# Six buffers for scattered rows, an earlier scatter, and three moved steps in a graph and expert kernel

## The edit

`m16` gets a sixth buffer, each buffer is a slice of its own, and the closing waits count the uses of each. GpSimd scatters a row tile four tiles behind the one whose root it has just taken, not five. ScalarE copies the transposes of tile n-2 before it normalizes tile n, not after. In the counting stage VectorE's split of the normalized rows and TensorE's transposes of them move one chunk later (from tile 2 on for the split). The first expert's three row groups are asked for by SyncE, ahead of its other transfers, and not by GpSimd.

```diff
-MR = 5
+MR = 6
-                m16 = BIG[:, 12800:23040].rearrange("p (s h d) -> p s h d", s=MR, h=2)
+                m16 = [BIG[:, at:at + 2048].rearrange("p (h d) -> p h d", h=2) for at in (12800, 14848, 16896, 18944, 20992, 36864)]
...
                         for j in range(NT):
                             root_of(pool, j, j, moments2, root2)
-                            if j >= 5:
-                                send(j - 5)
-                        for j in range(NT - 5, NT):
+                            if j >= 4:
+                                send(j - 4)
+                        for j in range(NT - 4, NT):
                             send(j)
...
                         for n in range(NT + 3):
+                            if 2 <= n < NT + 2:
+                                feature_hi(n - 2)
                             if n < NT:
                                 norm_row(n)
-                            if 2 <= n < NT + 2:
-                                feature_hi(n - 2)
...
-                                if u == 5:
+                                if u == 6:
                                     turn(t)
...
-                                if u == 4:
+                                if u == 5:
                                     split(t)
...
                     def _(sp):
+                        def rows_in():
+                            for i in range(3):
+                                sp.dma_start(g_row[0:UNIT, i, :].bitcast(F32), xs[i * UNIT:(i + 1) * UNIT, :]).then_inc(g0_in[i], 16)
+
+                        rows_in()
                         sp.dma_start(b1T[:, :, :], b1).then_inc(b1_in, 16)
                         weights(4)
...
                         def move():
-                            for i in range(3):
-                                rows_in(0, i)
                             bias(0)
                             bias(1)
...
-                            pe.wait_ge(g_in[i], 16 * (e + 1))
+                            if e:
+                                pe.wait_ge(g_in[i], 16 * e)
+                            else:
+                                pe.wait_ge(g0_in[i], 16)
```

More of the change, by code:

```diff
@@ L288, in _ @@
                             sp.wait_ge(m_lo, j + 1)
-                            sp.dma_start(rows[j * P:(j + 1) * P, :], m16[:, j % MR, :, :].rearrange("p h d -> p (h d)").bitcast(F32)).then_inc(stored[j % MR], 16)
+                            sp.dma_start(rows[j * P:(j + 1) * P, :], m16[j % MR][:, :, :].rearrange("p h d -> p (h d)").bitcast(F32)).then_inc(stored[j % MR], 16)
                         for s in range(MR):
-                            sp.wait_ge(stored[s], 16 * (NT // MR))
+                            sp.wait_ge(stored[s], 16 * ((NT - 1 - s) // MR + 1))
                     @block.gpsimd
@@ L335, in send @@
                                 pool.indirect_dma_start(xs[:, :], bass.IndirectOffsetOnAxis(ap=place_i[:, j, i:i + 1], axis=0),
-                                                        m16[:, j % MR, :, :].rearrange("p h d -> p (h d)").bitcast(F32), None).then_inc(sent[j % MR], 16)
+                                                        m16[j % MR][:, :, :].rearrange("p h d -> p (h d)").bitcast(F32), None).then_inc(sent[j % MR], 16)
                         pool.wait_ge(filled, 48)
@@ L340, in _ @@
                             root_of(pool, j, j, moments2, root2)
-                            if j >= 5:
-                                send(j - 5)
-                        for j in range(NT - 5, NT):
+                            if j >= 4:
+                                send(j - 4)
+                        for j in range(NT - 4, NT):
                             send(j)
                         for s in range(MR):
-                            pool.wait_ge(sent[s], 32 * (NT // MR))
+                            pool.wait_ge(sent[s], 32 * ((NT - 1 - s) // MR + 1))
                     @block.scalar
@@ L422, in norm_row @@
                                 act.wait_ge(sent[j % MR], 32 * (j // MR))
-                            act.activation(m16[:, j % MR, 0, :], m32, ACT.Copy).then_inc(m_hi, 1)
+                            act.activation(m16[j % MR][:, 0, :], m32, ACT.Copy).then_inc(m_hi, 1)
                         def feature_hi(j):
@@ L546, in turn_rows @@
                                 for k in range(KD):
-                                    mm = pe.transpose(m_ps[h][:, k * P:(k + 1) * P], m16[:, j % MR, h, k * P:(k + 1) * P], ident[:, :])
+                                    mm = pe.transpose(m_ps[h][:, k * P:(k + 1) * P], m16[j % MR][:, h, k * P:(k + 1) * P], ident[:, :])
                             mm.then_inc(m_turned, 1)
@@ L786, in row_lo @@
                             dve.wait_ge(m_hi, j + 1)
-                            dve.tensor_tensor(m16[:, j % MR, 1, :], m32, m16[:, j % MR, 0, :], ALU.subtract).then_inc(m_lo, 1)
+                            dve.tensor_tensor(m16[j % MR][:, 1, :], m32, m16[j % MR][:, 0, :], ALU.subtract).then_inc(m_lo, 1)
                         def feature_lo(j):
@@ L917, in experts @@
                 w_in = [sem(f"moe_w_in{r}") for r in range(4)]
+                g0_in = [sem(f"moe_g0_in{r}") for r in range(3)]
                 g_in = [sem(f"moe_g_in{r}") for r in range(3)]
@@ L965, in rows_in @@
                         def rows_in(e, i):
-                            if e:
-                                pool.wait_ge(x_turned, 3 * e - 2 + i)
+                            pool.wait_ge(x_turned, 3 * e - 2 + i)
                             pool.dma_start(g_row[0:UNIT, i, :].bitcast(F32), xs[e * GROUP + i * UNIT:e * GROUP + (i + 1) * UNIT, :]).then_inc(g_in[i], 16)
@@ L1002, in _ @@
                                 for s in g_in:
-                                    pool.wait_ge(s, 16 * 8)
+                                    pool.wait_ge(s, 16 * 7)
                                 for s in b2_in:
                                     pool.wait_ge(s, 16 * 4)
-                                used = [b1_in, w_hi, w_lo, x_turned, x_hi, x_lo, h_ok, gelu_ok, h_hi, h_lo, y_ok, y_out, *w_in, *g_in, *b2_in, *stored]
+                                used = [b1_in, w_hi, w_lo, x_turned, x_hi, x_lo, h_ok, gelu_ok, h_hi, h_lo, y_ok, y_out, *w_in, *g0_in, *g_in, *b2_in, *stored]
                                 for s in used:
```

## The program it belongs to

```python
x = x + _L0_gnn_ref(_layernorm(x), edge_index, L0_gnn_W, L0_gnn_b)        # 1250 x 1024, 20000 edges
x = x + _L0_ffn_ref(_layernorm(x)[None], gate_w, w1, b1, w2, b2)[0]       # 8 experts, top 2
x = x + _L1_gnn_ref(_layernorm(x), src, dst, W_self0, W_neigh0, b0, W_self1, W_neigh1, b1)
x = x + _L1_ffn_ref(_layernorm(x)[None], w_gate, w_up, w_down)[0]

# _L0_gnn_ref: h = x @ W.T + b; out[row] = sum of deg[row]**-.5 * deg[col]**-.5 * h[col]
# _L0_ffn_ref: probs = softmax(x @ gate_w.T); the two best experts of each row;
#              y = gelu(x @ w1[e] + b1[e]) @ w2[e] + b2[e], weighted by their probabilities
```

## The kernel as it stood

| what | value |
|---|---|
| median of three runs | 1365.55 us (1364.84 to 1366.44) |
| the profiled execution | 1364.09 us, span 1362.4 us |
| TensorE (PE) busy | 1232.0 us, 90% of the span |
| VectorE (DVE), ScalarE (ACT), GpSimd (POOL) busy | 699.5, 408.1, 205.2 us |
| 170 to 204 us (counting) | PE 30.26 us, DVE 29.31 us of 34, granted clock 1.00 |
| 306 to 340 us (neighbour sums, routing) | PE 31.16 us of 34, granted clock 0.95 |
| 340 to 374 us (end of routing) | PE 8.04 us of 34, granted clock 0.55 |
| 374 to 408 us (first expert's start) | PE 19.99 us of 34, granted clock 0.64 |

### One profiled run, no edit

How to read it: one execution, slowest core, us unless ns; L and a number is a source line. 1 busy time by engine, 2 the same in 40 slices (tenths; PEclk the granted TensorE clock), 3 DMA queues, 4 the chain that set the end, 5 groups by cost and what they waited for, 6 DMA issues and landing times.

```text
span 1362.4 us, 18022 instructions
## 1 busy us (share of the span) xinstructions
PE 1232.0 (90%) x7234; PEld 645.1 (47%) x7234; DVE 699.5 (51%) x1319; ACT 408.1 (30%) x509; POOL 205.2 (15%) x365
## 2 busy tenths in 40 slices
PE   4888989899269999999399999999999999999994
PEld 1344444344146666666144455555544444444441
DVE  7987885675535555545366343232234434435443
ACT  4323323443244444444154411322121111111111
POOL 2110110133411111100453100000000021211210
PEclk7999999999569999999699999999999999999996
DMA  9500003023587776764454120231122110101101
GB/s 374 218 17 29 32 17 137 31 93 140 216 270 239 240 236 226 236 217 148 172 199 162 59 74 32 85 101 62 63 76 99 59 60 6 57 32 49 44 16 44
DMA packets 53082, 158.91 MB, mean 117 GB/s; under 512 B 6106, under 2 KB 6362, under 8 KB 52992
## 3 DMA queue, kind: packets, MB, share of 16 engines
q1 hardware_dynamic: 35232, 92.67, 19.2%
q0 software_dynamic: 16320, 59.78, 13.2%
q10 hardware_dynamic: 1440, 5.24, 1.0%
HBM read 109.55 MB, written 48.11 MB: 116 GB/s over the span
## 4 chain that ended last, share of the span: by engine, by line
PE 49%; DVE 1%; DMA 0%; ACT 0%; POOL 0%; issue 0%; DVEq 0%; POOLq 0%
PE ps_t L1535 8%; PE ps_t L1559 8%; PE ps_t L1577 8%; PE ps_t L1607 8%; PE ps_t L1569 6%; PE ps_t L1626 6%; PE ps_t L1646 3%; PE ps_t L1655 1%; PE ps_t L1522 1%; DMA BIG<-results,slot_i 0%; PE ps_t L1616 0%; DVE BIG L1761 0%; PE ps_t L1634 0%; POOL rstd L130 0%; DVE ffn_vmax L1796 0%
## 5 line engine op out<-in xcount | busy, mean ns | idle before, releaser
L1124 PE MATMUL ps_e<-BIG 128*112 128x512 f16 x576 | 128.0, 379 | 0.0
L1109 PE MATMUL ps_e<-BIG 128*128 128x336 f16 x768 | 113.3, 310 | 1.0 <-ACT BIG L1041 1.0
L494 PE MATMUL ps_l<-BIG 128*128 128x512 f16 x480 | 112.6, 386 | 1.1 <-DVE BIG L636 1.1
L1153 DVE SCALAR_TENSOR_TENSOR BIG<-BIG 128x1024 f16<-128x1024 f32 x68 | 82.2, 1223 | 57.8 <-ACT BIG L1037 57.7
L1535 PE MATMUL ps_t<-BIG 128*128 128x512 f16 x480 | 107.5, 385 | 1.2 <-issue 1.2
L1607 PE MATMUL ps_t<-BIG,X 128*128 128x512 f16 x480 | 105.2, 379 | 0.0
L1559 PE MATMUL ps_t<-BIG 128*128 128x512 f16 (+1 forms) x576 | 105.1, 344 | 0.0
L1577 PE MATMUL ps_t<-BIG,X 128*128 128x512 f16 x480 | 103.9, 379 | 0.0
L536 PE MATMUL ps_l<-BIG 128*128 128x512 f16 x400 | 90.8, 388 | 5.9 <-DVE X L776 4.7
L1124 PEld LDWEIGHTS ps_e<-BIG 128*112 128x112 f16 x576 | 73.2, 130 | 45.8
L1109 PEld LDWEIGHTS ps_e<-BIG 128*128 128x128 f16 x768 | 75.6, 99 | 38.7 <-issue 2.3
(11 more groups left out here) (226 smaller groups left out, 1629.4 us busy)
## 6 DMA issues: line engine op xcount, KB each, us to landing
BIG<-w SPq DMA_DIRECT2D x60, 512.0 KB, 5.3
xs<-BIG SPq DMA_DIRECT2D x3, 3584.0 KB, 32.2
g_row<-xs POOLq DMA_DIRECT2D x24, 448.0 KB, 6.8
results<-BIG POOLq DMA_DIRECT2D x24, 448.0 KB, 4.7
X<-x SPq DMA_DIRECT2D x18, 512.0 KB, 6.9
stage_t<-s SPq DMA_DIRECT2D x32, 256.0 KB, 3.3
rows<-BIG SPq DMA_DIRECT2D x10, 512.0 KB, 2.6
xres<-X ACTq DMA_DIRECT2D x10, 512.0 KB, 4.1
```

Source lines behind the costliest of these rows:

```text
L494: mm = pe.matmul(h_ps[:, h, :], xT[:, j % 2, a, k, :], w[:, k, b, h * HALF:(h + 1) * HALF], start=bool(first and (j or i % 3 == 0)), stop= ...
L1109: mm = pe.matmul(h_ps[m % 2], w1s[:, k, b, f * P:(f + 1) * P], xT[:, e % 2, a, k, :], start=(k == 0 and a + b == 0), stop=(k == KD - 1 and ...
L1124: mm = pe.matmul(y_ps(m)[:, h * HALF:(h + 1) * HALF], hT[:, a, k, i * UNIT:(i + 1) * UNIT], w2s[:, k, b, h * HALF:(h + 1) * HALF], start=( ...
L1153: dve.scalar_tensor_tensor(lo_, src, WS, hi_, ALU.mult, ALU.subtract).then_inc(w_lo, 1)
```

## On the chip

The edit saved 1.5% of the run time.

The changed kernel takes 1345.31 us (median of four runs, 1344.99 to 1345.68) against 1365.19 us for the kernel before on the same chip. The ratio is 0.9851, with a 95% interval of 0.9839 to 0.9864, so the change takes away 19.9 us. The forecast was 1341 us, between 1332 and 1352.

The account below looks back on a forecast made before the run. The prediction took the kernel to be bound by TensorE, with gains where it stands idle. It summed 9 + 6 + 5.5 + 5 = 25.5 us, less about one for collisions, to 1341 us, between 1332 and 1352.

Parts of the forecast that it names:

- Routing: Neighbour sums: ScalarE's 3.91 us scatter wait no longer delays the copy; 6 us won in the loop, 5.5 in the tail.
- only half of the 10.90 us would go: Routing tail: the last row still needs moments, root and norm, so only some 5.5 us of TensorE's 10.90 us wait go.
- the six buffers together with the scatter one tile earlier: Routing: with both, ScalarE's 3.91 us wait for the scatter ends two tiles ahead.
- Counting: Counting stage, paced by VectorE: the split moved behind the next chunk uses its 2.50 us wait for ScalarE; 9 us won.
- the fear that the split would stall as long one chunk later: Counting: late transposes and copies cost eight tiles some 2.5 us each, 20 us, giving 1369 us; chance of slower 0.03.
- eight tiles at about 1.1 us: 9 us: Counting stage: the loop of dependences shortens by about one chunk in each of eight tiles, 9 us in all.
- First rows: Experts' start: the first expert's rows, asked for first and by SyncE instead of GpSimd, win 5 us.
- asked for first and by SyncE they should land some 5 us sooner: Experts' start: the first rows, which had waited beside weights and biases, land some 5 us sooner.
- the second weights are not needed until the first layer is done: Experts' start: claim made beside asking for the rows first, which was to win 5 us.
- a deduction of one: Whole kernel: about one us taken off the 25.5 us sum for what collides.
- four terms: The summed gains: counting 9 us, routing loop 6, routing tail 5.5, first rows 5.

## Afterwards

### Why the prediction was right, and which terms were off

The main cause of the outcome is the routing stage behind the first graph layer, where ScalarE's wait for a scatter held up the copies that TensorE was waiting for. With its three edits put back (five buffers, scatter five tiles behind, norm ahead of the copy) and the rest left changed, the kernel took 1359.5 us, against 1345.3 with them and 1365.2 before: 14.2 of the 19.9 us.

**Routing, predicted 6 us in the loop and 5.5 us in the tail: right.** In the kernel before, GpSimd issued the scatter of row tile n-5 just after the root of tile n, and ScalarE needed that scatter's buffer 1.1 us later (345.77 and 346.88 at the last tile). It stood still for 3.9 us, with the copy of the transposes of tile n-2 behind it in program order, and the next transposes on TensorE waited for that copy. In the loop this stopped TensorE at row tiles 4 and 6, by 2.40 and 2.24 us (at the second of them the copy ended at 328.86 and the transposes began at 328.96); after the last product it was 10.90 us. In the traces the loop gave 7.5 us (6.3 to 13.8 us gained between the first transposes and those after the last product), of which some 1.1 us came from an early tile that the forecast did not count, and the tail 5.6 us. The forecast's reason why only half of the 10.90 us would go, that the last row still needs its moments, root and norm, is what the trace shows: counted from the transposes that follow the last product, the last row's norm still starts 5.2 us later, as before (326.63 to 331.80, and 340.47 to 345.64), and what shrank lies behind it; the transposes of the last tile start 11.2 us later (337.83), where it was 16.8 us (357.30).

The three edits are not a sum. With the norm put back ahead of the copy alone the kernel took 1347.6 us, with the old buffers and the old scatter alone 1350.8 us; that is 2.3 and 5.5 us, together 7.8, against 14.2 with both undone. Each edit by itself cuts the chain from scatter to copy to transposes, and the loop needs only one cut: with either it keeps 10.0 us a tile. What each gives on top is tail: the order 1.7 us and the scatter 4.7 us, measured from the first transposes to the last scatter. The prediction credited the six buffers together with the scatter one tile earlier; with five buffers and the earlier scatter the kernel took 1345.7 us, so the earlier scatter is enough, and the sixth buffer adds nothing measurable to it. Whether a sixth buffer with the old scatter would have been enough as well is open.

**Counting, predicted 9 us: mechanism right, size too large.** In an ordinary tile VectorE's only stall was its split, waiting 2.50 us for ScalarE, and one chunk (about 1.2 us) was moved into it; the wait fell to 1.40 us, so the fear that the split would stall as long one chunk later did not come true. The forecast took 1.1 us for eight tiles. Of the eight intervals from one tile's split to the next, the trace shows 1.1 us (18.9 to 17.8 us) in four. Three hold further rounds of chunks: there VectorE waits for TensorE as well, and that wait grew from 2.12 to 2.73 us, since TensorE's transposes (1.06 us) now stand right before those rounds; these three together gave 0.8 us. The first is 16.30 us in both (48.36 to 64.66, and 47.93 to 64.23): tile 1's split stayed where it was and tile 2's moved, so after the change this interval holds one chunk more, and what that is worth is read only behind the last split, where 20.2 us to the end of the stage became 19.6. With 0.4 us that lie ahead of the stage's first split and are not the edit's, the stage gave 6.2 us between the traces; with the split put back alone the kernel took 1352.1 us, 6.8 us more. The term that was mis-sized is "eight tiles at about 1.1 us: 9 us": the row read was of an ordinary tile and was taken for all; it measured 5.8 us between the traces, the 0.4 us left out.

**First rows, predicted 5 us: wrong.** The step "asked for first and by SyncE they should land some 5 us sooner" was half true: the first rows were transposed 3.8 us after SyncE's start instead of 6.6. The forecast followed the rows only. ScalarE waits for the first layer's bias ahead of all its work in this stage, and the bias, 16 KB, now stood behind three transfers of 448 KB on SyncE's queue. It landed 8.7 us after it was asked for, where it had taken 1.5 us (and took 1.5 us again with the bias asked for first), and the copies of the transposes waited for it. From SyncE's start to the first matmul it took 16.5 us in place of 15.7.

The Trainium skill, in "DMA: Bandwidth & Descriptors", section "Queues, rings and completion order", says that each DMA engine takes a ring's descriptors in ring order, and that SyncE's queue is one ring on each. The 8.7 and 1.5 us here agree with it.

Nor would the right order have given the 5 us. With the bias asked for first, the kernel took 1346.4 us: the first matmul came 2.5 us sooner, but ScalarE's splits of the second layer's weights stand ahead of its first activation, waited 6.0 us for those weights, and stopped TensorE for 2.99 us. The forecast's remark that "the second weights are not needed until the first layer is done" holds for TensorE's second layer, not for ScalarE's program order. With the bias first the first layer ended 32.9 us after SyncE's start, with the change as it stands 32.5, before it 32.0. All that while the profile has the DMA engines full (busy share 1.01 to 1.05 in each of the three traces), so the transfers themselves may be the limit; that is argued and not shown, and neither fewer bytes nor other orders on ScalarE were tried.

So 25.5 us were forecast before a deduction of one, and 19.9 came (19.2 between the two traces): counting short by about 3, the first rows by about 6 (0.8 us lost in place of 5 won), the routing over by about 2, and 0.7 us between the traces lie behind the first expert's first matmul and have no cause assigned. The total came within 5 us of the forecast with one of four terms of the wrong sign; the width of the range, 20 us, covered that.

### What to carry to other kernels

When a buffer's reuse waits for a transfer, look first at when the transfer is issued: one turn sooner did here what a further buffer was meant to do. An in-order engine passes any wait on to whatever stands behind it, so put work that is already ready ahead of work that has to wait, and before moving a transfer to the head of a queue list everything that queue carries and who waits for it. Count a gain per tile only over the tiles that have the stall read from the row.

### What was not expected of the hardware

Two waits of TensorE of nearly the same length differed in what they cost in clock. In the kernel before, the granted clock in the stretches (columns: stretch and its length in us, busy us and instruction count of TensorE matmuls, weight loads, VectorE, ScalarE, GpSimd, granted clock, DMA share, GB/s) around the wait of 2.40 us that ends at 306.60 stayed at full speed, and after the wait of 2.24 us that ends at 328.96 it fell:

```profile
307.00:317.00 10.00, 10.00 (x78) 5.28 (x76) 4.88 (x23) 3.67 (x6) 3.86 (x7) 1.00 0.40 160
...
329.00:332.00 3.00, 3.00 (x39) 1.90 (x40) 2.83 (x11) 0.60 (x4) 2.34 (x6) 0.67 0.34 135
332.00:335.00 3.00, 3.00 (x12) 1.28 (x11) 1.55 (x12) 0.96 (x1) 1.87 (x2) 0.76 0.57 227
```

The 0.67 and 0.76 are means over stretches that hold both levels: in steps of 1 us the clock reads 1.00 up to 330, 0.50 from 330 to 333 and 1.00 again from 334. The 40 matmuls of that tile took 10.31 us in place of 8.79, so this wait cost 2.24 us and then 1.5 us more, and both went with the change. The kernel with the routing edits undone repeats it: full speed after its wait of 2.38 us, the lower level (0.50, 1.2 of 2.4 GHz) from 324 to 327 us, behind the wait of 2.23 us, with a tile of 11.4 us (323.26 to 334.70) in place of 10.0. What tells the two waits apart stays open.
